# Row tiles of 32 partitions for the queries and keys of each attention head

**Trace summary.** How to read it: one execution, slowest core, us unless ns; L and a number is a source line. 1 busy time by engine, 2 the same in 40 slices (tenths; PEclk the granted TensorE clock), 3 DMA queues, 4 the chain that set the end, 5 groups by cost and what they waited for, 6 DMA issues and landing times.

```text
span 283.7 us, 5396 instructions
## 1 busy us (share of the span) xinstructions
PE 240.1 (85%) x1621; PEld 169.4 (60%) x1621; DVE 205.1 (72%) x493; ACT 167.6 (59%) x431; POOL 148.0 (52%) x204
## 2 busy tenths in 40 slices
PE   0375889996999998999498999979996999899973
PEld 0245456464656574666498899965673766475532
DVE  5989498998677775574465666667786679978781
ACT  1041666574666875674465666657773586587940
POOL 8663952442658776333034656563640763966530
PEclk9995978998589999799689999999997599999995
DMA  6038329177143149275200010101553210100511
GB/s 181 15 61 102 60 70 148 41 156 134 45 124 106 40 113 233 69 197 164 78 12 28 28 37 28 37 28 47 161 94 37 68 29 0 42 1 5 149 37 37
DMA packets 22613, 21.56 MB, mean 76 GB/s; under 512 B 2448, under 2 KB 17936, under 8 KB 22592
## 3 DMA queue, kind: packets, MB, share of 16 engines
q1 hardware_dynamic: 21104, 17.95, 27.6%
q0 software_dynamic: 1488, 3.35, 4.9%
HBM read 9.74 MB, written 5.13 MB: 52 GB/s over the span
## 4 chain that ended last, share of the span: by engine, by line
PE 47%; DVE 17%; issue 13%; DMA 8%; SPq 4%; POOL 4%; ACT 4%; POOLq 1%; DVEq 0%; ACTq 0%
PE ps L487 13%; PE ps L468 11%; PE ps L498 11%; DVE mneg L677 6%; DVE xn L659 4%; DMA f_dram<-ysb,dest 3%; SPq L364 3%; DMA kst<-khl 3%; DMA wall<-in_w_ffn_dram 2%; PE ps L444 2%; PE ps L531 2%; PE ps L540 2%; ACT probs L924 2%; POOL f_dram L1090 1%; PE ps L451 1%
## 5 line engine op out<-in xcount | busy, mean ns | idle before, releaser
L924 ACT ACTIVATE probs<-ps 128x256 f32<-128x256 f32 (+1 forms) x256 | 100.8, 443 | 53.3 <-PE ps L487 51.3
L677 DVE TENSOR_REDUCE mneg<-ps 128x1 f32<-128x384 f32 (+1 forms) x192 | 103.6, 594 | 32.6 <-PE ps L468 31.1
L487 PE MATMUL ps<-qst,kst 97*128 97x256 f32 (+1 forms) x256 | 93.0, 377 | 1.8 <-DVE ysb L795 1.4
L468 PE MATMUL ps<-kst,qst 96*128 96x256 f32 (+1 forms) x256 | 75.8, 352 | 7.8 <-issue 4.0
L487 PEld LDWEIGHTS ps<-qst,kst 97*128 97x128 f32 x256 | 51.0, 203 | 39.1 <-ACT probs L924 22.1
L468 PEld LDWEIGHTS ps<-kst,qst 96*128 96x128 f32 x256 | 49.5, 208 | 16.6 <-issue 8.4
L1072 POOL TENSOR_SCALAR_AFFINE_SELECT probs<-probs 128x512 f32<-128x512 f32 x48 | 30.5, 636 | 55.0 <-ACT probs L924 54.7
L498 PE MATMUL ps<-probs,vp 128*32 128x256 f32 (+1 forms) x512 | 50.1, 468 | 0.6 <-ACT oT L933 0.3
L1078 POOL TENSOR_SCALAR_AFFINE_SELECT probs<-probs 128x512 f32<-128x512 f32 x48 | 30.8, 642 | 19.8 <-ACT probs L924 19.7
L1090 POOL DMA_INDIRECT f_dram<-ysb,dest x23 | 22.7, 987 | 32.5 <-POOL dest L1086 18.0
L553 PE MATMUL ps<-zT,pool_ws 128*128 (+1 forms) x184 | 26.7, 293 | 5.3 <-DVE pool_ws L780 5.3
(11 more groups left out here) (120 smaller groups left out, 241.1 us busy)
## 6 DMA issues: line engine op xcount, KB each, us to landing
wall<-in_w_ffn_dram SPq DMA_DIRECT2D x8, 514.0 KB, 4.5
qst<-qhl SPq DMA_DIRECT2D x96, 32.0 KB
kst<-khl SPq DMA_DIRECT2D x9, 256.0 KB, 5.8
xn<-in_x_dram SPq DMA_DIRECT2D x8, 256.0 KB, 3.2
z_dram<-pool_ws SPq DMA_DIRECT2D x1, 1483.5 KB, 10.9
pool_ws<-z_dram SPq DMA_DIRECT2D x1, 1483.5 KB, 8.9
zrow<-f_dram SPq DMA_DIRECT2D x4, 256.0 KB, 3.9
kst<-khl POOLq DMA_DIRECT2D x3, 256.0 KB, 6.6
```

Source lines behind the costliest of these rows:

```text
L468: mm = nc.tensor.matmul(ps[:, SM + n % RINGS, w * i:w * (i + 1)], qst[0:96, r, j, P * qt:P * (qt + 1)], kst[0:96, b % 2, g, P * lo:P * hi] ...
L487: nc.tensor.matmul(ps[:, st_bank(n), 0:P * (hi - lo)], kst[0:97, b % 2, g, P * kt:P * (kt + 1)], qst[0:97, u % QRING, j, P * lo:P * hi], s ...
L677: nc.vector.tensor_reduce(dst, src, AX.X, ALU.max, negate=True).then_inc(s_max, 1)
L924: nc.scalar.activation(probs[:, t % RING, j, 0:P * (hi - lo)], ps[:, st_bank(n), 0:P * (hi - lo)], ACT.Exp, scale=SCALE).then_inc(exp_done, 1)
```

**Old kernel.**

| what | value |
|---|---|
| time, median of 3 runs | 280.03 us (279.74 to 284.65) |
| span of the profiled execution | 283.7 us (the times are without the profiler) |
| TensorE matmul busy | 240.1 us, 85% |
| TensorE weight load busy | 169.4 us, 60% |
| VectorE busy | 205.1 us, 72% |
| ScalarE busy | 167.6 us, 59% |
| GpSimd busy | 148.0 us, 52% |
| score matmuls, L487 | 256, mean 377 ns |
| matmuls of the maxima, L468 | 256, mean 352 ns |
| weighted sum, L498 | 512, mean 468 ns |
| chain that ended last | PE 47%, DVE 17%, issue 13%, DMA 8%, SyncE's queue 4% |

**Reference program.**

```python
q, k, v = (heads(Wq), heads(Wk), heads(Wv))              # B, 16 heads, 512, 8
attn = jnp.einsum('bhqd,bhkd->bhqk', q, k) * SCALE
band = jnp.abs(idx[:, None] - idx[None, :]) <= WINDOW    # WINDOW = 128
attn = softmax(jnp.where(band, attn, -jnp.inf))
s = jnp.einsum('bhqk,bhkd->bhqd', attn, v) ... @ Wo.T
...
xn = _layernorm(x)
g = _silu(ffn(xn))        # 8 experts, D=128, F=512, expert by argmax of xn @ centroids.T
return x + s * g
```

**Modification.** Each head of a group gets 32 partitions of its own: three slots of 8 for the three products, and partition 24 for the maximum (queries) or the one (keys). A score contracts 25 rows and a maximum 24, in row tile j for head j. Queries and keys of a whole batch are placed at once, in rings of three batches; a batch takes 12 copies for the queries and 12 for the keys. The zero fills of the queries are gone, and the ones of the keys come by three copies. The maxima item of query tiles 0 and 3 now holds both tiles of one head, where it held one tile of two heads.

```diff
-    QRING = 6
+    KRING = 3
+    HR = 32
+    TERMS = 3
...
+    def placed_at(b):
+        return max(0, G * b - 5)
...
-        qst = sb("qst", [P, QRING, 4, S], F32R)
-        kst = sb("kst", [P, 2, G, S], F32R)
+        qst = sb("qst", [P, KRING, G, S], F32R)
+        kst = sb("kst", [P, KRING, G, S], F32R)
...
+        def head_rows(j, n):
+            return slice(HR * j, HR * j + n)
+
+        def q_slots(engine, b, slots):
+            for slot_n, part in slots:
+                for j in range(4):
+                    o = HR * j + DH * slot_n
+                    engine.dma_start(raw(qst[o:o + DH, b % KRING, :, :]), raw(qhl[HR * j:HR * (j + 1), part, :])
+                                     ).then_inc(q_placed_in(b)[0], 16)
 
         def k_slots(engine, b, slots):
-
             for slot_n, part in slots:
-                engine.dma_start(raw(kst[32 * slot_n:32 * slot_n + 32, b % 2, :, :]),
-                                 raw(khl[:, part, :])).then_inc(k_placed_in(b)[0], 16)
+                for j in range(4):
+                    o = HR * j + DH * slot_n
+                    engine.dma_start(raw(kst[o:o + DH, b % KRING, :, :]), raw(khl[HR * j:HR * (j + 1), part, :])
+                                     ).then_inc(k_placed_in(b)[0], 16)
...
-                sp.dma_start(raw(qst[96:97, u % QRING, :, :]), raw(mT[:, u % 2, :])).then_inc(m_placed[u % QRING], 16)
...
+                sp.dma_start(raw(qst[TERMS * DH:P:HR, b % KRING, g, :]), raw(mT[:, u % 2, :])
+                             ).then_inc(m_placed[u % 2], 16)
...
             for u in range(UNITS):
-                if u % 2 == 0 and u + 4 < UNITS:
-                    place_q(u // 2 + 2)
+                for b in range(1, B):
+                    if u == placed_at(b):
+                        place_q(b)
+                        if b >= 2:
+                            place_k(b)
                 if u == E - 1:
                     sp.dma_start(wall[:, :, O_B2:WW], b2.partition_broadcast(P)).then_inc(w_in, 16)
                 if u < E:
                     sp.dma_start(wall[:, u, 0:O_B2], w_ffn[:, u, :]).then_inc(w_in, 16)
                 if u + 2 < UNITS:
                     place_m(u + 2)
-                if u % G == 0 and u + G < UNITS:
-                    place_k(u // G + 1)
+                if u == placed_at(1):
+                    place_k(1)
...
-                for i, j in enumerate(heads):
+                rows = head_rows(j, TERMS * DH)
+                for i, qt in enumerate(qts):
+                    lo, hi = q_tiles(qt)
+                    w = P * (hi - lo)
                     mm = nc.tensor.matmul(ps[:, SM + n % RINGS, w * i:w * (i + 1)],
-                                          qst[0:96, r, j, P * qt:P * (qt + 1)],
-                                          kst[0:96, b % 2, g, P * lo:P * hi], start=True, stop=True)
+                                          qst[rows, b % KRING, g, P * qt:P * (qt + 1)],
+                                          kst[rows, b % KRING, g, P * lo:P * hi], start=True, stop=True)
...
-                nc.tensor.matmul(ps[:, st_bank(n), 0:P * (hi - lo)], kst[0:97, b % 2, g, P * kt:P * (kt + 1)],
-                                 qst[0:97, u % QRING, j, P * lo:P * hi], start=True, stop=True).then_inc(st_full, 1)
+                rows = head_rows(j, TERMS * DH + 1)
+                nc.tensor.matmul(ps[:, st_bank(n), 0:P * (hi - lo)], kst[rows, b % KRING, g, P * kt:P * (kt + 1)],
+                                 qst[rows, b % KRING, g, P * lo:P * hi], start=True, stop=True).then_inc(st_full, 1)
...
-            clear_q(0)
-            first_rstd(0)
-            clear_q(1)
-            for b in range(1, B):
+            for b in range(B):
                 first_rstd(b)
...
-            nc.gpsimd.memset(raw(kst[96:97, :, :, :]), 1.0).then_inc(kst_ones, 1)
-            pool.wait_ge(kst_ones, 1)
```

More of the change, by code:

```diff
@@ L62, in build @@
     LAG = 2
-    QRING = 6
+    KRING = 3
+    HR = 32
+    TERMS = 3
     RING = 3
     VW = DH + 1
-    ITEMS = 2 * 2 + 2 * 4
+    ITEMS = 4 + (QT - 2) * 4
     PER_STEP = 3
@@ L83, in item_of @@
         u, i = divmod(n, ITEMS)
[L84 to L89, removed]
+        return u, (0, QT - 1) if i < 4 else (i // 4,), i % 4
     def first_item(t):
         return AHEAD + PER_STEP * t
+    def placed_at(b):
+        return max(0, G * b - 5)
     tasks = []
@@ L105, in build @@
             tasks.append((t, "max_t", u + 1))
[L106 to L109, removed]
+        for later in range(1, B):
+            if u == placed_at(later) and kt == 0:
+                tasks.append((t, "q_proj", later))
+            if u == placed_at(later) and kt == 2:
+                tasks.append((t, "k_proj", later))
         if kt == 3 and 1 <= u <= UNITS:
@@ L228, in build @@
         vp_set = sem("vp_set")
-        qst_zero = sem("qst_zero")
         kst_ones = sem("kst_ones")
@@ L241, in build @@
         lo_done = sem("lo_done")
-        q_placed = [sem(f"q_placed{r}") for r in range(QRING // 2)]
-        first_k_placed = sem("first_k_placed")
-        k_placed = [sem(f"k_placed{r}") for r in range(2)]
+        q_placed = [sem(f"q_placed{b}") for b in range(B)]
+        k_placed = [sem(f"k_placed{b}") for b in range(B)]
+        ones_set = sem("ones_set")
         s_full = sem("s_full")
         s_max = sem("s_max")
-        m_placed = [sem(f"m_placed{r}") for r in range(QRING)]
+        m_placed = [sem(f"m_placed{r}") for r in range(2)]
         st_full = sem("st_full")
@@ L323, in s_width, with q_placed_in @@
             return (hi - lo) * P
+        Q_HI, Q_LO = [(0, 0), (1, 0)], [(2, 1)]
         K_HI, K_LO = [(0, 0), (2, 0)], [(1, 1)]
+        def q_placed_in(b):
+            return q_placed[b], 16 * 4 * TERMS
         def k_placed_in(b):
-            return (first_k_placed, 16 * 3) if b == 0 else (k_placed[b % 2], 16 * 3 * ((b + 1) // 2))
+            return k_placed[b], 16 * 4 * TERMS
+        def head_rows(j, n):
[6 more added lines that the diff above has]
+                                     ).then_inc(q_placed_in(b)[0], 16)
         def k_slots(engine, b, slots):
             for slot_n, part in slots:
-                engine.dma_start(raw(kst[32 * slot_n:32 * slot_n + 32, b % 2, :, :]),
-                                 raw(khl[:, part, :])).then_inc(k_placed_in(b)[0], 16)
+                for j in range(4):
+                    o = HR * j + DH * slot_n
+                    engine.dma_start(raw(kst[o:o + DH, b % KRING, :, :]), raw(khl[HR * j:HR * (j + 1), part, :])
+                                     ).then_inc(k_placed_in(b)[0], 16)
         x_tok = x.rearrange("(c p) d -> p c d", p=P)
@@ L356, in load_x_again, with place_q @@
                 sp.dma_start(xn[:, QT * b:QT * (b + 1), :], x_tok[:, QT * b:QT * (b + 1), :]).then_inc(x_again[b], 16)
[L358 to L380, removed]
+            def place_q(b):
+                sp.wait_ge(misc_empty, emptied("q_proj", b))
+                if b >= KRING:
+                    sp.wait_ge(st_full, 16 * G * (b - KRING + 1))
+                q_slots(sp, b, Q_HI + Q_LO)
             def place_k(b):
                 sp.wait_ge(misc_empty, emptied("k_proj", b))
-                if b >= 2:
-                    sp.wait_ge(st_full, 16 * G * (b - 1))
+                if b >= KRING:
+                    sp.wait_ge(st_full, 16 * G * (b - KRING + 1))
                 k_slots(sp, b, K_HI + K_LO)
@@ L389, in place_m @@
                 sp.wait_ge(misc_empty, emptied("max_t", u))
-                if u >= QRING:
-                    sp.wait_ge(st_full, 16 * (u - QRING + 1))
-                sp.dma_start(raw(qst[96:97, u % QRING, :, :]), raw(mT[:, u % 2, :])).then_inc(m_placed[u % QRING], 16)
-            sp.wait_ge(qst_zero, 1)
+                b, g = u // G, u % G
+                if b >= KRING:
+                    sp.wait_ge(st_full, 16 * G * (b - KRING + 1))
+                sp.dma_start(raw(qst[TERMS * DH:P:HR, b % KRING, g, :]), raw(mT[:, u % 2, :])
+                             ).then_inc(m_placed[u % 2], 16)
+            sp.wait_ge(ones_set, 1)
+            for r in range(KRING):
+                sp.dma_start(raw(kst[TERMS * DH:P:HR, r, :, :]).rearrange("j g (n k) -> j (g n) k", k=P),
+                             oneF[0:4, :].unsqueeze(1).broadcast_to([4, G * QT, P])).then_inc(kst_ones, 16)
             sp.wait_ge(hi_done, 1)
-            q_slots(0, Q_HI)
+            q_slots(sp, 0, Q_HI)
             sp.wait_ge(lo_done, 1)
-            q_slots(0, Q_LO)
-            place_q(1)
+            q_slots(sp, 0, Q_LO)
             place_m(0)
@@ L456, in maxima_item @@
             def maxima_item(n):
[L457 to L460, removed]
+                u, qts, j = item_of(n)
+                b, g = u // G, u % G
                 if n % ITEMS == 0:
-                    pair, nr = u // 2, QRING // 2
-                    pe.wait_ge(q_placed[pair % nr], 16 * 12 * (pair // nr + 1))
+                    pe.wait_ge(*q_placed_in(b))
```

(26 more changed lines are left out.)

**Forecast.** TensorE was taken as full in attention, with VectorE and ScalarE holding a step at about 1.8 to 1.9 us after the change. Terms +9 +1 -13 gave -3 us, less a lower clock's cost: 279 us, 268 to 291.

**Effect.** The kernel now needs 28.2% more time.

The kernel after takes 359.96 us (median of 4, 358.01 to 360.71) against 280.6 us before on the same chip: a ratio of 1.282, 95% interval 1.2747 to 1.2893. It is slower by 79 us. The spans of the two profiled executions, 359.0 and 283.7 us, differ by 75.3 us: the FFN starts 58.4 us later, takes 1.7 us less, and the attention after it takes 18.6 us more (113.0 instead of 94.4 us, from the end of the last FFN matmul).

What follows compares the result with a forecast made beforehand.

Steps and rivals of the forecast that it cites:

- Row tiles overlap.: Score and maxima matmuls in attention: row tiles were expected to run concurrently, as column tiles of the weighted sum already do.
- Seven matmuls a step at about 0.09 us instead of 0.18 us save some 0.6 us of a step of 2.2 us.: Attention steps on TensorE: overlapping score and maxima matmuls save some 0.6 us, until VectorE and ScalarE hold the step.
- the 13 us that the forecast took off: Second half of attention, after the FFN: the sum's term of -13 us, from 96 us becoming about 83.
- what a lower clock costs: TensorE after the idle stretch: a loss to be taken off the forecast gain of 3 us, given no size.
- the forecast 1.8 to 1.9: Length of an attention step after the change, 1.8 to 1.9 us, held there by VectorE and ScalarE.
- The 96 us of attention after the FFN become about 83.: Second half of attention: with no wait on the weight load and no late keys, 96 us become about 83.
- Unit 5 of attention starts at about 101 us instead of 98.: SyncE's queue: batch 2's 24 copies, about 17 us, stand before unit 5's maxima row; start about 101 us, not 98.
- The FFN starts 8 to 9 us late.: SyncE's queue: batch 3's copies delay the last FFN weight load to near 147 us; FFN 8 to 9 us late.
- Twelve key copies at the start cost 1 us or so.: Start of the kernel: twelve key copies add 1 us or so; the zero fills were off the path.
- The FFN takes its 50 us.: The FFN, once started late, was expected to take 50 us as before.
- The way to the other side: Row tiles don't overlap, or switches drain the array: second half gives nothing, about 291 us; slower by over 2% had 0.28.

**Why the prediction was wrong.**

The prediction was 279 us, 268 to 291; the kernel takes 360 us, 1.28 times the time before.

**The main cause.** Scores and maxima in row tiles of 32 partitions keep TensorE's granted clock at its lower level of 1.2 GHz through most of attention: 0.57 before the FFN and 0.53 after it, against 0.90 and 0.94 in the kernel before, although TensorE is busy for 100 of the 105.7 us after it. Everything on TensorE then takes longer, also what was not changed: the eight passes of the weighted sum over 256 columns went from 0.64 to 1.08 us. With the new layout kept and the queue eased, whole-array matmuls instead of row tiles (all 128 partitions contracted, so that each score is the sum over the group's four heads) brought the clock after the FFN from 0.53 to 1.00 and the time from 326.2 to 286.3 us. TensorE waits 1.4 us at the end of the FFN in both; the whole array keeps the clock through it, the row tiles have lost it a few microseconds later. Counted without the zero fills that this run needed, the row tiles cost 45.9 us (39.2 us with the old queue order). In the old layout, with only the contraction shortened, 65 rows took 300.2 us and 64 rows 382.5 us (362.4 in the shortest of four), at equal steps of 3.55 us at the lower clock. Why row tiles hold the clock down, no run shows.

**The second cause, of nearly the same size,** is SyncE's queue. Each batch's 24 copies stand in one block of 17 to 18 us ahead of work that is needed at once. With only the order changed (weight loads first, key copies one unit after the query copies) the time fell from 360.0 to 326.2 us, 34 us (41 us with the whole array contracted).

Step by step:

- *Row tiles overlap.* Right. Matmuls of scores and maxima in four row tiles start within 0.01 us, where they started 0.18 us apart.
- *"Seven matmuls a step at about 0.09 us instead of 0.18 us save some 0.6 us of a step of 2.2 us."* This is the step that failed, and with it the 13 us that the forecast took off. The saving was computed at the clock of the kernel before, and what a lower clock costs stood in the sum without a figure, and only for the time after an idle stretch. Where the kernel after did run at full clock, from 96 to 112 us, a step took 1.95 us (105.62 to 107.57), near the forecast 1.8 to 1.9; the same step at the lower clock took 2.99 us (273.12 to 276.11).
- *The 96 us of attention after the FFN become about 83.* It took 113.0 us. Counted in the same way, from the end of the last FFN matmul, it was 94.4 us before. With whole-array matmuls in the new layout it took 85.6 us at clock 1.00, with no row tiles overlapping at all. So most of the hoped-for gain was to be had without row tiles. It probably comes from queries and keys that are in place early: the kernel before waits 2.65 us at 214 to 217 us ahead of the first maxima of batch 3, whose key copies were issued at 208 to 210 us, and its clock is 0.54 in the ten microseconds that follow. No run shows that by itself.
- *Unit 5 of attention starts at about 101 us instead of 98.* The mechanism was right, the size off, and not by the clock alone: by the forecast's own rows, 24 copies of 17 us from 84.8 us on and a landing of 1.9 us give 104 us and not 101. TensorE was idle for 13.3 us, since the maxima row was issued behind 24 copies and then took 8.7 us from its issue at 119.1 us to land, where such a copy took 1.9 us in the median of the kernel before.
- *The FFN starts 8 to 9 us late.* Again the right mechanism: it started 58 us late, 20.05 us of them TensorE idle right ahead of it. From the issue of the maxima row ahead of batch 3's copies to the first FFN matmul it took 34 us, where the forecast had 25: the block took 17.2 us as predicted, but the first FFN matmul then came 15.6 us after the issue of the last weight load (181.71 to 197.27), where it came 7.9 us after it before. Easing the queue alone brought the FFN forward by 37.6 us; the other 21 us are mainly the slow steps at the lower clock, for with the whole array contracted as well the FFN started at 149.5 us, 5.5 us of it the later start by the zero fills.
- *Twelve key copies at the start cost 1 us or so.* The first maxima came 2.3 us later (33.87 us instead of 31.55). Batch 1 had no term at all: its twelve key copies took 9.5 us to issue (66.84 to 76.34) where three had taken 1.9 us, and TensorE waited 7.0 us ahead of its first maxima instead of 2.4 us.
- *The FFN takes its 50 us.* Right: 48.8 us, against 50.4 before.
- *The way to the other side* was named as row tiles that don't overlap or that drain the array, at 291 us. They do overlap, and at the lower clock steps of 64 and 65 rows are equal, so no cost of a switch shows there. The real way, the clock, was not among the rivals. A sign of it was in the profile before: the clock was 0.72 in 20 to 32 and in 62 to 80 us and 0.69 in 220 to 230 us, each time around a wait of 2.4 to 3.7 us, and after the last of them it stayed at 0.50 from 217 to 225 us with TensorE busy all the time.

The Trainium skill, "TensorE: Matmul & The Clock Gate", section "What's actually happening", says that the clock is set by how busy the array has recently been. If busy meant what the profile's busy row shows, the clock would have stayed up with 100% busy, which these runs contradict: in the kernel before, TensorE 100% busy goes with 1.00 at 200 to 210 us and with 0.50 at 217 to 225 us; with 64 rows contracted, it goes with 0.50 at 105 to 135 us. What the chip counts, no run here shows.

Left open: how fast row tiles would be with the clock held up through all of attention was not tried; the 16 us at full clock are too short to tell. Nor is it shown why 65 rows lose part of the clock against 97, and the run with 65 rows is a single one. Row tiles of 64 in the new layout were not tried.

**What to carry to other kernels.**

Before a matmul is cut to a small contraction, look at the granted clock and not only at the busy share: on a kernel whose other matmuls are on the whole array, the change can halve the clock of all of them (the weighted sum went from 0.64 to 1.08 us here), and queries filled up with zeros to contract over the whole array, as in the kernel before, were the faster choice. Test it first by the smallest edit, contracting fewer rows in the old layout: products are left out then, but the clock is seen before a new layout is written. And when one copy becomes four, count the issue time of the block (0.7 us each here) against what stands behind it in the same queue, and put first what is needed first.

**What was not expected.**

- One row of contraction, 64 instead of 65, moved the kernel from 300.2 to 382.5 us, while 32 and 64 rows had nearly the same median (382.7 and 382.5 us).
- With 64 rows TensorE was 100% busy with the clock at 0.50 over stretches of 30 and 60 us; the clock stays down without any wait.
- Overlapping row tiles probably still pay at the lower clock: at clocks of 0.53 and 0.52 the attention after the FFN took 113.0 us with four tiles side by side, and 144.2 us with all heads in one row tile of 32. The layouts differ too, so the overlap alone is not shown.
